# Router slots, quad masks and the order at the end of a fused attention and expert kernel

### What does this kernel compute?

```python
xn = _layernorm(x)                       # x: 8 x 512 x 128
q, k, v = heads(xn @ Wq), heads(xn @ Wk), heads(xn @ Wv)   # 16 heads of 8
q, k = _apply_rope(q), _apply_rope(k)
scores = where(causal, q @ k.T / dk ** 0.5, -inf)
attn = softmax(scores) @ v @ Wo
logits = relu(xn @ rw1 + rb1) @ rw2 + rb2          # 512 hidden, 8 experts
vals, ids = top_k(logits, 2); probs = softmax(vals)
# rows of each expert in token order, at most 512 of them
h = relu(disp @ ew1 + eb1); eo = h @ ew2 + eb2
ffn = sum over the 2 choices of eo[id, pos] * prob * keep
out = x + attn + ffn
```

### What does the change do?

It does six things. A router's four hidden products move from slots 2, 3, 4, 5 to 2, 3, 5, 6, and its logits from slot 7 to 8; the sum of the logits stays in slot 9. The routing of the first four batches is spread over six slots instead of three. The second half of the routing on VectorE (ranks, firsts and slots) moves two slots later, which takes it out of the last slots of quad 6, and the scatter starts two slots later; one normalisation of quad 6 goes behind that quad's last row maximum. Quad 28 is masked by a TensorE product in each unit instead of GpSimd's selects. Quad 16 uses bank 7 for its side products, where it used the bank of the weighed values. At the end the last addition of expert rows goes behind the first tile's scaling, the fourth tile is weighed earlier on TensorE, and ScalarE copies all four tiles before the first turned one.

```diff
-    ROUTER_HIDDEN, LOGITS, SUM, KEEP = (2, 3, 4, 5), 7, 9, 10
+    ROUTER_HIDDEN, LOGITS, SUM, KEEP = (2, 3, 5, 6), 8, 9, 10
...
-    SCATTER_FROM, SCATTER_TO = ROUTED + 14, EXPERT_AT[0] - 20
+    SCATTER_FROM, SCATTER_TO = ROUTED + 16, EXPERT_AT[0] - 20
...
-    MASKED_BY_PE = [*range(8, 15), 29, 30, 31]
+    SIDE = range(8, EXPERT_AT[0] // NU + 1)
+
+    MASKED_BY_PE = [*range(8, 15), 28, 29, 30, 31]
...
-    FFN_AT = [(2, 0), (2, 2), (2, 4), (2, 8), (3, 0), (3, 1), (3, 9), (3, 10)]
+    FFN_AT = [(2, 0), (2, 2), (2, 4), (2, 8), (3, 0), (3, 1), (3, 9)]
...
-            return bank_misc if g in UNSHARED else bank_o
+            return bank_misc if g in SIDE else bank_o
...
-                    if n == start:
+
+                    slots = range(start, start + 6) if i == 0 else (start, start, start + 1, start + 1, start + 2, start + 2)
+                    if n == slots[0]:
                         best_of(0, i)
+                    if n == slots[1]:
                         rank_best(0, i)
-                    if n == start + 1:
+                    if n == slots[2]:
                         mark_best(0, i)
+                    if n == slots[3]:
                         best_of(1, i)
-                    if n == start + 2:
+                    if n == slots[4]:
                         rank_best(1, i)
+                    if n == slots[5]:
                         mark_best(1, i)
...
-                    if n == ROUTED + 11 + 3 * k:
+                    if n == ROUTED + 13 + 3 * k:
                         route_ranks(k)
-                    if n == ROUTED + 12 + 3 * k:
+                    if n == ROUTED + 14 + 3 * k:
                         route_firsts(k)
-                    if n == ROUTED + 13 + 3 * k:
+                    if n == ROUTED + 15 + 3 * k:
                         route_slots(k)
...
-                            if (j, a) == (2, 9):
+                            if (j, a) == (2, NA - 1 if b == 1 else 9):
                                 finish_norm(b - 1)
...
-            for t in range(3):
+            scale_tile(0)
+            add_ffn(B - 1)
+            for t in range(1, 3):
                 scale_tile(t)
             add_tile(0)
...
-            for t in range(3):
+            for t in range(TS):
                 copy_tile(t)
-            copy_turned(0)
-            copy_tile(3)
-            for t in range(1, TS):
+            for t in range(TS):
                 copy_turned(t)
...
-                            pe.wait_ge(s["res_added"], (UNSHARED[-1] + 1) // QUADS - 1)
+                            pe.wait_ge(s["rope_mul"], 2 * prepared(SIDE[-1] // QUADS) + 1)
...
-                            if g in UNSHARED:
+                            if g in SIDE:
                                 side_free(b, j)
...
-                        if u == weigh_at(g, 0) and g > 0 and g not in UNSHARED:
+                        if u == weigh_at(g, 0) and g > 0 and g not in SIDE:
...
             weigh_tile(2)
+            weigh_tile(3)
             turn_tile(1)
             turn_back(0)
-            weigh_tile(3)
             turn_tile(2)
```

### What does the profiler show before the change?

One profiled execution on the slowest core, in us unless ns is written; L12 is line 12 of the kernel. 1 busy time (PEld: TensorE's weight loads), 2 busy tenths in 40 slices (PEclk: granted clock), 3 DMA queues, 4 the chain that ended last, 5 costly groups with the idle time before them and its releaser, 6 DMA issues.

```text
span 456.7 us, 9502 instructions
## 1 busy us (share of the span) xinstructions
PE 423.8 (93%) x3098; PEld 226.2 (50%) x3098; DVE 356.2 (78%) x1163; ACT 288.5 (63%) x553; POOL 260.3 (57%) x460
## 2 busy tenths in 40 slices
PE   6989998999997789999999899999899999999896
PEld 2434544445434435554445356746376565646444
DVE  4878897876769978988999787777897667677635
ACT  1434777676776447776777677575757567575573
POOL 5112664343342377877788445768878597686500
PEclk9899999899999889999999999999999999999999
DMA  7453575533124234484455437554737555631467
GB/s 207 121 128 72 169 166 141 157 106 80 45 61 136 78 94 112 123 229 157 126 153 164 112 92 188 129 122 128 158 107 171 173 117 122 179 58 47 76 179 215
DMA packets 63595, 59.36 MB, mean 130 GB/s; under 512 B 10370, under 2 KB 52022, under 8 KB 63546
## 3 DMA queue, kind: packets, MB, share of 16 engines
q1 hardware_dynamic: 55696, 54.99, 43.3%
q0 software_dynamic: 6656, 3.38, 6.0%
q10 hardware_dynamic: 1194, 0.38, 0.4%
HBM read 34.57 MB, written 26.90 MB: 135 GB/s over the span
## 4 chain that ended last, share of the span: by engine, by line
PE 64%; DVE 17%; ACT 6%; issue 6%; DMA 4%; POOL 2%; SPq 1%; POOLq 0%; DVEq 0%; ACTq 0%
PE bank L1347 13%; PE bank L1328 11%; PE bank L1298 9%; PE bank L1394 6%; PE bank L1386 5%; PE bank L1257 5%; DVE bank L662 5%; PE bank L1279 2%; ACT probs L1166 2%; DMA rope<-ffn_rows 2%; PE bank L1303 2%; DMA res<-in_L_attn_x_dram 2%; PE bank L1264 2%; DVE rmax L665 2%; PE bank L1367 1%
## 5 line engine op out<-in xcount | busy, mean ns | idle before, releaser
L662 DVE CUSTOM_DVE_ANT_0 bank<-bank,wide_mask 128x512 f32<-128x512 f32 (+3 forms) x360 | 190.2, 568 | 62.7 <-PE bank L1298 61.7
L1166 ACT ACTIVATE probs<-bank 128x512 f32<-128x512 f32 x320 | 182.3, 599 | 88.8 <-PE bank L1328 67.3
L986 POOL TENSOR_SCALAR_AFFINE_SELECT probs<-probs 128x256 f32<-128x256 f32 (+1 forms) x220 | 85.5, 479 | 96.9 <-ACT probs L1166 96.1
L1328 PE MATMUL bank<-Q,K 74*128 74x512 bf16 (+3 forms) x512 | 123.1, 302 | 4.7 <-ACT probs L1166 3.9
L1298 PE MATMUL bank<-K,Q 72*128 72x512 bf16 (+3 forms) x360 | 102.7, 324 | 4.7 <-DVE rmax L662 3.2
L1347 PE MATMUL bank<-probs,vaug 128*32 128x512 f32 (+1 forms) x992 | 80.3, 445 | 2.5 <-POOL probs L986 2.3
L1328 PEld LDWEIGHTS bank<-Q,K 74*128 74x128 bf16 x512 | 46.6, 99 | 71.9 <-issue 37.9
L927 POOL DMA_INDIRECT slot_rows<-xrow,slot x64 | 66.2, 1034 | 20.2 <-issue 17.5
L973 POOL DMA_INDIRECT ffn_rows<-eo,back x32 | 50.5, 1577 | 14.7 <-POOL eo L962 7.4
L662 DVE DVE_READ_ACCUMULATOR2_ANT rmax<- 128x1 f32 x360 | 50.5, 140 | 0.0
L1347 PEld LDWEIGHTS bank<-probs,vaug 128*32 128x32 f32 x992 | 26.6, 110 | 46.8 <-issue 36.3
(11 more groups left out here) (161 smaller groups left out, 503.7 us busy)
## 6 DMA issues: line engine op xcount, KB each, us to landing
Q<-q_dram SPq DMA_DIRECT2D x31, 288.0 KB
K<-k_dram SPq DMA_DIRECT2D x93, 96.0 KB
o_dram<-osb SPq DMA_DIRECT2D x28, 256.0 KB
q_dram<-parts SPq DMA_DIRECT2D x8, 384.0 KB
k_dram<-parts SPq DMA_DIRECT2D x24, 128.0 KB
ffn_rows<-w2s SPq DMA_DIRECT2D x9, 256.0 KB, 3.7
slot_rows<-w2s SPq DMA_DIRECT2D x8, 264.0 KB, 4.5
dsp<-slot_rows SPq DMA_DIRECT2D x8, 264.0 KB, 3.6
```

Of the source, the lines that this page charges most:

```text
L662: ins = v.tensor_tensor_reduce(row, row, wide_mask[:, S - keys:S], 1.0, -BIG, ALU.add, ALU.max, found[:, i:i + 1])
L986: p.affine_select(out=tile, in_=tile, compare_op=ALU.is_ge, fill=0.0, base=0, pattern=[[0, tiles], [1, P]], channel_multiplier=-1).then_in ...
L1166: a.activation(probs[:, j % 2, u * 512:(u + 1) * 512], b_banks[n][:], ACT.Exp, scale=SCALE).then_inc(s["exp_done"], 1)
L1328: ins = t.matmul(b_banks[n][:, c:c + w], K[0:BROWS, j, h, kt * P:(kt + 1) * P], Q[0:BROWS, j, h, kt * P:S], start=(i == 0 or not masked), ...
```

### What were the times without the change?

| | before |
|---|---|
| median of 3 runs | 459.2 us (459.0 to 459.7) |
| profiled execution | 458.42 us, span 456.7 us |
| TensorE busy | 423.8 us (93%) |
| VectorE busy | 356.2 us (78%) |
| ScalarE busy | 288.5 us (63%) |
| GpSimd busy | 260.3 us (57%) |
| mean granted TensorE clock | 0.985 |

### What happened to the run time?

The edit cost 1.7% of the run time.

The changed kernel takes 466.1 us (median; 464.9 to 467.0) against 459.2 us: the measured ratio is 1.017, with a 95% interval of 1.014 to 1.020 (the two medians alone give 1.015). It is slower, where 456.7 us and a gain were predicted. All ratios and intervals here leave out runs more than 1.5% above the fastest run of the same kernel.

A forecast was written before the change was run, and what follows sets the result against it. Bounds: TensorE in router quads, VectorE's chain from quad 6 to 7, and at the end GpSimd's last expert, expert-row loads and VectorE's additions. Gains 1.3 + 1.0 + 0.2 = 2.5 us, from 459.2 to 456.7 us; range 454.2 to 459.2 us.

The forecast's parts named there:

- the router's slots: Router quads: products hardly waited, the free slot wins little, one slot less before the sum costs some tenths; counted 0.
- The rival that was named: Routers: all six sums wait about 0.6 us for the logits' copy, 3.6 us, giving 460.3 us; chance of slower 0.10.
- The masks of quad 28: Quad 28: the 2.3 us wait for GpSimd's masks goes, some 1.0 us of mask products come; gain about 1.3 us.
- The order at the end: End: a 0.69 us addition leaves the path, 1.01 us of weighing moves into a wait; 1.0 us of 1.7 counted.
- Quads 6, 7 and 16: These quads: VectorE's same work in another order ends before the same addition; gain counted 0.2 us.

### Why was the prediction wrong?

**The main cause.** The router's new slots made the kernel slower by themselves: alone on the kernel before they cost 2.0% (466.8 us, interval 1.5% to 2.5%), and with them put back and all else of the change kept, the kernel took 456.7 us (0.4% faster than before, interval 0 to 0.7%). In the trace the stretch from quad 0 to quad 5 grew from 79.6 to 89.7 us. Of these 10.1 us, 2.7 us are more idle time of TensorE (4.2 to 6.9 us) and 7.3 us are the same 489 products made at a lower granted clock (0.90 instead of 0.98).

**The step that failed: the router's slots, counted at 0.** The prediction said that a slot less between logits and sum might cost some tenths of a us for each router, but it put the whole term at nothing, because the logits and their sum had waited only 0.2 us each, for the hidden rows and for the logits' copy. (The hidden products themselves had waited 2.4 us for the input that ScalarE copies, which it left out; the change brought that to 2.0 us.) The term measured 10.1 us. Two things were not seen.

First, the waits, 2.7 us more in all. In quads 0 to 5 the logits' copy came to 0.8 us of waits and the row maxima to 2.5 us, where the kernel before showed neither; some others shrank. The longest of them has a cause of its own: ScalarE's order changes with the slots, so that GpSimd's sine product (1.27 us) starts earlier and falls beside VectorE's normalisation. In the trace that takes 2.29 us instead of 1.11 us, and TensorE waits 1.51 us for the row maximum behind it. With the sine product of two batches moved to VectorE the normalisation was back at 1.19 us and that wait at 0.42 us. The Trainium skill, page "SBUF — State Buffer", section "Who interferes with whom", says that VectorE in a mode with two ports and GpSimd take a pair of ports in turn, the second waiting for the whole instruction, and that a tensor_scalar can enter such a mode; the 1.18 us that the normalisation lost beside a product of 1.27 us agree with that.

Second, the clock. The sum was worked out as if every product kept its duration. TensorE's granted clock has two levels here, and it went to the lower one, 1.2 GHz, more often than before: in the ten us from 60 us on, behind the wait of 1.51 us, it was 0.66 in the mean. That the clock and not the waits makes most of the loss is shown by the run with the logits back in slot 7 and all else of the change kept. Its idle time in quads 0 to 5 was the same as in the changed kernel (7.0 and 6.9 us), its clock there 1.00, and the stretch took 81.4 us instead of 89.7 us. The Trainium skill, page "TensorE: Matmul & The Clock Gate", in its Part 1 on the clock gate, says that "the default state is throttled, and activity releases the throttle". The trace agrees in so far as half clock comes in quads 1 to 8, behind waits (and once ahead of quad 0), and is absent between quads 9 and 28, where TensorE hardly waits; but not every wait is followed by it. In the kernel before, the 2.3 us for the masks of quad 28 left the clock at 1.00, and so did a wait of 1.60 us in quad 1 with the logits back in slot 7.

**The rival that was named.** The strongest way to the other side was that all six routers' sums wait about 0.6 us, giving 460.3 us. The six waits came, but with 1.5 us in all. This named the right part of the change and the wrong price: at an unchanged clock the slots would have cost the 2.7 us of waits in this trace, and they cost 10.1.

**The masks of quad 28: right, and a little better than foretold.** Forecast were 1.3 us, from a wait of 2.3 us less 1.0 us of mask products. From quad 28 to quad 30 the kernel gained 1.73 us: 0.60 us more in quad 28 and 2.33 us less in quad 29.

**The order at the end: about 0.4 of the 1.0 us, the rest luck.** Forecast were 1.0 us: an addition of 0.69 us leaves the path, and the fourth tile's weighing of 1.01 us moves into a wait. The addition left, but the weighing did not find a wait: 1.67 us of it, for two tiles, came onto the path. From the landing of the second load of expert rows to the end it took 10.0 us instead of 10.4 us. The stretch behind the last exponential still lost 0.9 us, because the two loads took 8.32 us together instead of 8.84 us. The order has no share in that: in the kernel before with nothing but the router's new slots they took 8.23 us, as these lines show, and from their landing to the end it took 10.4 us as in the kernel before.

```profile
445.85 4.21 DMA rope<-ffn_rows
...
450.81 4.02 DMA rope<-ffn_rows
```

**Quads 6, 7 and 16: no difference.** Forecast were 0.2 us. Quads 5 to 8 took 45.25 us before and 45.21 us after, at a lower clock (0.92 and 0.85) with less idle time, and quad 16 took 10.94 us both times.

**What is open.** Why one arrangement with 7 us of idle time is followed by half clock and another is not, the runs don't settle. The meeting of sine product and normalisation is not the answer by itself. With the logits back in slot 7 it happened twice (2.29 us each), and quads 0 to 5 ran at a clock of 1.00; with the sine product moved away it did not happen, the kernel ran at 1.003 of the time before instead of 1.017, and yet its profiled execution had a clock of 0.92 in these quads. Of the two halves of the router's change the late logits are the one that the loss needs: with them back in slot 7 the changed kernel ran at 1.000 of the time before. Whether they suffice is not settled: alone on the kernel before they gave 459.1 to 470.5 us over ten runs, with a median of 464.1 us. With 24 extra products of TensorE, four at each router, the clock of the stretch was 0.96 instead of 0.90 in one profiled execution each and the kernel took 463.4 us, a ratio of 1.010 whose interval touches that of the change.

### What carries over to other kernels?

Where TensorE is nearly full and close to its neighbours' pace, count a change of order twice: once by the waits that it makes, and once for the same products at a lower granted clock; here the second part was 7.3 of 10.1 us. Ask also whether TensorE has time to give: in quads 5 to 8, with 8.3 us idle before, a clock of 0.81 instead of 0.92 cost only 0.8 us when the logits were back in slot 7. A shift of one slot on one engine moves the other engines too; look which operations of VectorE and GpSimd come to lie side by side. A saving behind a measured wait, that for the masks of quad 28, was forecast here to half a us; a claim that a place has no waits is no forecast that it will have none.

### What did the runs show of the hardware that was not expected?

- The same program ran at different mean clocks. Of 38 runs of the kernel before beside the experiments, 36 took 456.8 to 460.6 us: those at a clock of 0.989 or more 457.0 to 458.4 us, those at 0.978 or less 458.3 to 460.6 us. The other two took 464.4 and 467.4 us, at 0.974 and 0.967.
- Four normalising operations of VectorE took 2.29 and 2.31 us beside a GpSimd product of 1.27 and 1.29 us, and 1.10 to 1.23 us otherwise, in the traces of the kernels before and after.
- With 24 more products, quads 0 to 5 took 87.5 us instead of 89.7 us, at a clock of 0.96 instead of 0.90, in one profiled execution each.
